# Gate matmuls on quarters of the array, and four orders changed, in an eight-core convolution kernel

## Chip, cores and metric

The kernel runs on the 8 cores of one Trainium2 chip, one image of the batch per core. All cores run the same program and do not talk to each other. The metric is the device time in microseconds (us) of the slowest core; lower is better.

## What is computed

The input is x of shape (8, 64, 64, 16). Two blocks follow each other. In the first, a small convolution gives each pixel an angle; features are averaged along the direction of that angle and across it (9 taps each, bilinear); a two-layer gate on these averages scales x. The second block is a spectral one: layer norm, projection, 2D FFT, a GELU layer on the spectrum, inverse FFT, residual; then layer norm, projection, depthwise convolution, GELU, projection, residual.

```python
# block 1, x: (8, 64, 64, 16)
h = relu(conv3x3(x, w3) + b3)
theta = pi * sigmoid(conv1x1(h, w1) + b1)
tan = oriented_pool(x, cos(theta), sin(theta))      # mean of 9 bilinear samples
nor = oriented_pool(x, -sin(theta), cos(theta))
r = relu(conv1x1(concat(tan, nor), wr) + br)
a_tan, a_norm = split(sigmoid(conv1x1(r, we) + be))
x = (a_tan + a_norm) * x
# block 2
F = fft2(ln(x, g1, b1) @ w_te + b_te)
fc = gelu(concat(F.re, F.im) @ w_fc + b_fc)
x1 = x + ifft2(complex(fc)).re @ w_tp + b_tp
d = gelu(depthwise3x3(ln(x1, g2, b2) @ w_fe + b_fe, w_dw) + b_dw)
out = x1 + d @ w_fp + b_fp
```

## The kernel before

Each engine has its own hand-written instruction list, one function per engine; semaphores tie the lists together. There is no scheduler: the order of the work on an engine is the order of the code. `mm` (line 910) issues every matmul but one, `copy` (line 552) every plain copy of ScalarE (ACT), so many rows of the trace show the line of the helper. PSUM, the accumulators that TensorE (PE) writes, has eight banks of 512 fp32 per partition.

The work goes through these stages:

1. Angle and taps. PE convolves, ACT and VectorE (DVE) make sine, cosine and the tables of hat weights. `far(n)` (four calls on ACT) writes |n - distance| into PSUM, and DVE's `hat(n)` reads it back.
2. Turned tiles. For 19 offsets (`TILES`) PE makes a shifted feature tile of 128 x 512 in one bank: `from_tangent(s)` reads the lower 64 rows, `from_normal(s - 1)` the upper 64 rows, so two tiles are under way at once. The table `TURNED_BANKS` gives the bank of each tile. ACT's `keep(s)` copies the first 12 tiles out (`kept`), DVE multiplies each tile by its weight (`prod`), and PE folds the products into bank 0 (`folded`). Tile 6 takes the bank of tile 2, so PE waits for `keep(2)` ahead of it; GpSimd (POOL) makes the sums that the tiles read.
3. Gate. ACT copies the folded sum to `part`; PE transposes it (`rT_ps`), ACT and DVE apply relu (`rT`), PE multiplies by the block-diagonal gate weights onto a bias that ACT wrote earlier (`gate_ps`, bias in two copies), ACT takes tanh per half of the columns (`tg`), and DVE makes x2 = (sum of the two gates) * x, per half two instructions (lines 831 and 833).
4. Norm. DVE sums x2 (line 836), PE spreads the mean (`ln_ps`), DVE centres, ACT squares, DVE sums, PE multiplies again (`root_ps`). POOL makes `x2b` = x2 + bias in two halves (line 548), each as soon as its half of x2 is there; PE adds x2b to the output accumulators (`residual`), four channels of it ahead of the `root_ps` matmul.
5. Spectrum. Y, F, FT, G, Z, P are the steps of the transforms; after each, ACT copies half 0 out and DVE half 1 (`results`). ACT's GELU makes G; PE multiplies into `Z_ps`; ACT and DVE each copy four pieces of Z out (`Z_out`); PE's P matmuls wait for all of them. ACT loads the table of Abs_reciprocal_sqrt ahead of its four copies of Z, by a one-element activation into `touch` (line 660).
6. Tail. The second norm, the depthwise convolution in five pieces (`convolved(0..4)`), a GELU per piece on ACT (line 683), the last projection per piece (`project(0..4)`), the bias (line 411, DVE for pieces 0, 1, 2, 4 and ACT for piece 3), and three output transfers from SyncE's queue (SP), each waiting for the pieces that it carries.

`keep_clock(n)` issues n matmuls on zeros, which fill waits of PE.

The order on PE in the tail, which a sentence can hardly say:

```python
convolved(2)
project(0)
project(1)
pe.wait_ge(S("zT_late"), 2)
convolved(3)
convolved(4)
project(2)
project(3)
pe.wait_ge(S("y_sb0"), 2)
project(4)
```

Of the kernel before, what the change touches and what calls it, by code (L numbers as in the profile page):

```python
# [7 lines left out]
F32 = mybir.dt.float32  # L8
ALU = mybir.AluOpType
ACT = mybir.ActivationFunctionType  # L10
# [254 lines left out]
def oriented_mixer(nc, win_in, img_in, zeros_in, edges_in, front_in, place_in, turn_in, late_in, masks_in, spec_in, out,  # L265
                   front_at, place_at, turn_at, late_at, masks_at, spec_at):
    with ExitStack() as ctx:
# [5 lines left out]
        def S(name):  # L273
            if name not in sems:
                sems[name] = ctx.enter_context(nc.semaphore(name))
            return sems[name]
# [5 lines left out]
        def K(name):  # L282
            for at, tile in ((front_at, front_sb), (place_at, place_sb), (turn_at, turn_sb), (late_at, late_sb), (masks_at, masks_sb), (spec_at, spec_sb)):
                if name in at:
                    r, c, n = at[name]
                    return tile[0:r, c:c + n]
            raise KeyError(name)
# [57 lines left out]

        bank = [ctx.enter_context(nc.psum_tensor(f"bank{i}", [P, BANK], F32)) for i in range(8)]
        acc, gate_ps = bank[0], [bank[6], bank[1]]
        conv_ps, z_ps, ends_ps, proj_ps = bank[5][:, 0:4 * W], bank[5][:, 4 * W:5 * W], bank[5][:, 5 * W:5 * W + 2 * DEPTH], bank[6]
# [13 lines left out]
        far_ps = {1: taps_of(3, 0, 4), 2: taps_of(1, 0, 3), 3: taps_of(3, 0, 2), 4: taps_of(3, 4, 1)}  # L362
        rT_ps = [bank[2], bank[5]]
        ln_ps = [bank[4][:, 64 * j:64 * j + 64] for j in range(2)]
# [89 lines left out]
        def _(pl):  # L454
# [89 lines left out]

            for h in range(2):
                half = slice(32 * h, 32 * h + 32)
                pl.wait_ge(S("x2_made"), h + 1)
                pl.tensor_tensor(x2b[:, :, half].rearrange("p c x -> p x c"), x2[:, half, :], K("b_tp").unsqueeze(1).to_broadcast([P, W // 2, CH]), ALU.add).then_inc(S("x2b_made"), 1)

        @block.scalar  # L550
        def _(act):
# [37 lines left out]
            def keep(s):  # L589

                act.wait_ge(S("turned_ps"), s + 1)
                copy(kept[:, s, :], turned_ps[s][:, :]).then_inc(S("kept_sb"), 1)
# [10 lines left out]
            far(2)  # L603
            keep(0)
            act.wait_ge(S("hats_made"), 1)
            far(3)
            far(4)
            for s in range(1, KEPT):
                keep(s)
                if s == SIDE_FROM:  # L610
                    act.wait_ge(S("side_t_made"), 1)
                if s >= SIDE_FROM:
                    side_far(s - SIDE_FROM - T, s - SIDE_FROM - T + 1)
# [5 lines left out]

            for h, last in enumerate((17, 15)):  # L620
                act.wait_ge(S("prod_made"), 2 + PRODUCTS.index(last))
                copy(gate_ps[h][:, :].rearrange("p (x n) -> p x n", x=W // 2), K("be").unsqueeze(1).to_broadcast([P, W // 2, 2 * CH])).then_inc(S("gate_bias"), 1)
            act.wait_ge(S("masks_loaded"), 16)
# [10 lines left out]
            for h in range(2):  # L634
                act.wait_ge(S("gate_ps"), h + 1)
                act.activation(tg[:, 32 * h:32 * h + 32, :, :].rearrange("p x s c -> p (x s c)"), gate_ps[h][:, :], ACT.Tanh, scale=0.5).then_inc(S("tg_sb"), 1)  # L636

# [18 lines left out]
            for q in range(2):  # L656
                for n, h in enumerate((1, 0)):
                    act.wait_ge(S("G_ps"), 2 * q + n + 1)
                    act.activation(G[:, q, h, :], G_ps[q][h][:, :], ACT.Gelu, bias=K("b_fc")).then_inc(S("G_sb"), 1)  # L659
            act.activation(touch[:, :], clock_zeros[:, 0:1], ACT.Abs_reciprocal_sqrt, bias=1.0)  # L660
            for q in range(2):
                act.wait_ge(S("Z_ps"), q + 1)
                for ri in range(2):
                    Z_out(copy, q, 1, ri).then_inc(S("Z_sb1"), 1)
            results(act, copy, 0, "P", P_out)
            piece = [slice(16 * p, 16 * p + 16) for p in range(2)]
# [242 lines left out]
        def _(pe):  # L909
# [141 lines left out]
            gate_w = K("gate").rearrange("k (h n) -> k h n", h=2)  # L1051
            keep_clock(KEEP_PART[0], bank[7])
            for half in range(2):
# [4 lines left out]
                ins.then_inc(S("rT_ps"), 1)  # L1058
            keep_clock(KEEP_PART[1], bank[7])
            for q in range(4):  # L1060
                if q % 2 == 0:
                    pe.wait_ge(S(f"rT_sb{q // 2}"), 1)
                for h in range(2):
                    ins = mm(gate_ps[q // 2][64 * h:64 * h + 64, 256 * (q % 2):256 * (q % 2) + 256], rT[:, q, :], gate_w[:, h, :], False, True)
                if q % 2 == 1:
                    ins.then_inc(S("gate_ps"), 1)
# [12 lines left out]
            pe.wait_ge(S("spec_loaded"), 16)  # L1079
            keep_clock(KEEP_NORM[0], bank[5])  # L1080
            pe.wait_ge(S("ln0_sum"), 1)
            mm(ln_ps[0], K("half_mean"), st[:, 0, :]).then_inc(S("ln0_ps"), 1)
            keep_clock(KEEP_NORM[1], bank[5])
            pe.wait_ge(S("dcrow_sb"), 1)
            pe.wait_ge(S("x2b_made"), 2)
            residual(0, range(0, 4))
# [140 lines left out]
            project(0)  # L1227
            project(1)
            pe.wait_ge(S("zT_late"), 2)
            convolved(3)  # L1230
            convolved(4)
            project(2)
            project(3)
# [22 lines left out]
```

## Time and profile before

| what | value |
|---|---|
| time, median of 3 runs | 87.51 us (87.25 to 87.53) |
| time of the profiled execution | 87.25 us |
| its span, slowest core (core 4) | 85.5 us |
| spans of the eight cores | 84.4 to 85.5 us |
| mean granted clock of TensorE, by core | 0.992 to 0.998 |
| PE busy | 77.0 us (90%), 950 instructions |
| DVE / ACT / POOL busy | 46.3 / 38.8 / 27.9 us |
| chain that ended last, by engine | PE 69%, DVE 9%, ACT 9%, DMA 5% |

The span runs from the first to the last instruction of a core; the time has 1.75 us more, which lie outside of it. "The chain" follows the work back from the last instruction to what released it, and so tells which waits set the end. A busy PE is not PE at its peak. A matmul in fp32 shows as two records in a row's count.

### The profile page before, as it was taken

The numbers are of one execution on the slowest core, as the hardware profiler recorded it, in microseconds if no ns is written. First come the engines' busy times: TensorE is split into PE (matmuls) and PEld (weight loads), VectorE is DVE, ScalarE is ACT, GpSimd is POOL, SyncE is SP. The second block draws the span as 40 slices with busy tenths as digits, with TensorE's granted clock in tenths as the row PEclk, the third lists the DMA queues.
The fourth block names the chain that finished last, engine by engine and source line by source line (L and its number), as shares of the span: only waits on it lengthen the run. The fifth ranks groups of instructions, "written<-read, shape, count | busy, mean of one in ns | idle before, by whom it ended". The sixth has DMA issues, their size and how long they took to land.

```text
span 85.5 us, 2269 instructions; the slowest of 8 cores (84.4 to 85.5 us)
## 1 busy us (share of the span) xinstructions
PE 77.0 (90%) x950; PEld 51.9 (61%) x950; DVE 46.3 (54%) x120; ACT 38.8 (45%) x84; POOL 27.9 (33%) x52
## 2 busy tenths in 40 slices
PE   5998999999999999999999689997993999899940
PEld 5964975535563523334576578995392969677610
DVE  0000597799999999992014877564052157603440
ACT  4202138496799404001046638254799146831320
POOL 7100069978996499906500700000000000000000
PEclk9999999999999999999999999999999999999998
DMA  0997840250000000000000000000000000000012
GB/s 10 244 132 235 279 178 6 32 87 0 0 12 0 0 0 0 8 0 0 0 0 0 0 4 12 0 0 0 8 0 0 8 0 0 8 0 0 0 61 61
DMA packets 2437, 2.96 MB, mean 35 GB/s; under 512 B 1181, under 2 KB 1693, under 8 KB 2427
## 3 DMA queue, kind: packets, MB, share of 16 engines
q1 hardware_dynamic: 2283, 2.73, 13.0%
q8 instruction: 7, 0.11, 0.6%
q10 hardware_dynamic: 144, 0.09, 0.5%
q14 instruction: 3, 0.02, 0.1%
HBM read 2.54 MB, written 0.28 MB: 33 GB/s over the span
## 4 chain that ended last, share of the span: by engine, by line
PE 69%; DVE 9%; ACT 9%; DMA 5%; issue 3%; DVEq 1%; SPq 0%; ACTq 0%
PE bank L910 68%; DMA win<-in_win 5%; ACT prod L552 3%; DVE x L833 2%; ACT L660 2%; ACT prod L659 1%; DVE kept L831 1%; DVE st L890 1%; DVE st L852 1%; DVE st L836 1%; PE bank L1117 1%; ACT prod L636 1%; ACT hid L560 1%; DVE prod L411 1%; DVE kept L886 1%
## 5 line engine op out<-in xcount | busy, mean ns | idle before, releaser
L910 PE MATMUL bank<-near_diff,turn_c 64*64 64x512 f32 x60 | 16.6, 595 | 0.0
L910 PE MATMUL bank<-near_sum,turn_c 64*64 64x512 f32 x60 | 16.6, 594 | 0.0
L910 PE MATMUL bank<-clock_zeros 128*128 128x128 f32 x74 | 13.0, 328 | 1.0 <-DVE clock_zeros L696 1.0
L910 PEld LDWEIGHTS bank<-clock_zeros 128*128 128x128 f32 x74 | 11.0, 229 | 2.6 <-issue 1.2
L910 PEld LDWEIGHTS bank<-near_sum,turn_c 64*64 64x64 f32 x60 | 6.4, 132 | 6.5 <-issue 4.8
L910 PE MATMUL bank<-prod,place_c 128*64 128x512 f32 x40 | 9.2, 600 | 0.0
L552 ACT ACTIVATE prod<-bank 128x256 f32<-128x256 f32 (+1 forms) x14 | 5.7, 414 | 6.4 <-PE bank L910 4.3
L810 DVE TENSOR_TENSOR prod<-kept,bank 128x512 f32<-128x512 f32 x12 | 7.8, 677 | 0.0
L910 PE MATMUL bank<-near_sum,place_c 64*64 64x512 f32 x16 | 7.4, 602 | 0.1
L552 ACT ACTIVATE kept<-bank 128x512 f32<-128x512 f32 x12 | 6.8, 594 | 1.4 <-PE bank L910 1.4
L910 PE MATMUL bank<-projp,turn_c 64*64 64x512 f32 x16 | 7.3, 605 | 0.0
L910 PE MATMUL bank<-spec_c,prod 128*64 128x64 f32 (+1 forms) x192 | 5.5, 222 | 1.4 <-ACT prod L552 1.4
L910 PEld LDWEIGHTS bank<-near_diff,turn_c 64*64 64x64 f32 x60 | 6.5, 132 | 0.0
L910 PEld LDWEIGHTS bank<-spec_c,prod 128*64 128x64 f32 (+1 forms) x192 | 5.2, 128 | 1.7 <-issue 1.6
L910 PEld LDWEIGHTS bank<-prod,place_c 128*64 128x64 f32 x40 | 2.6, 136 | 4.9 <-issue 4.0
L910 PE MATMUL bank<-zT,cw 128*128 128x256 f32 (+1 forms) x20 | 4.5, 357 | 0.1
L910 PE MATMUL bank<-spec_c,kept 128*64 128x32 f32 (+1 forms) x96 | 4.6, 241 | 0.0
L476 POOL TENSOR_TENSOR near_sum<-projp 128x512 f32<-128x512 f32 x1 | 1.3, 1260 | 8.9 <-ACT projp L552 8.9
L910 PEld LDWEIGHTS bank<-spec_c,kept 128*64 128x64 f32 x96 | 4.0, 137 | 0.3
L810 DVE TENSOR_TENSOR prod<-bank,weights 128x512 f32<-128x512 f32 x6 | 4.1, 681 | 0.0
L473 POOL TENSOR_TENSOR near_diff<-projp 128x512 f32<-128x512 f32 x3 | 3.8, 1275 | 0.0
L472 POOL TENSOR_TENSOR near_sum<-projp 128x512 f32<-128x512 f32 x3 | 3.8, 1270 | 0.0
(178 smaller groups left out, 133.9 us busy)
## 6 DMA issues: line engine op xcount, KB each, us to landing
late_w<-in_late SPq DMA_DIRECT2D x1, 656.0 KB, 8.1
spec_c<-in_spec SPq DMA_DIRECT2D x1, 482.0 KB, 7.2
win<-in_win SPq DMA_DIRECT2D x2, 198.0 KB, 4.0
turn_c<-in_turn SPq DMA_DIRECT2D x1, 256.0 KB, 6.4
img<-in_img SPq DMA_DIRECT2D x1, 256.0 KB, 6.5
border<-border_scratch SPq DMA_DIRECT2D x2, 72.0 KB, 3.1
out<-prod SPq DMA_DIRECT2D x1, 128.0 KB, 1.8
out<-prod SPq DMA_DIRECT2D x2, 64.0 KB, 2.0
```

What stands on the lines that cost most here:

```text
L411: return op(dst, src, bias=K("b_fp")[rows, :], **how) if how else op(dst, src, K("b_fp")[rows, :], None, ALU.add)
L472: pl.tensor_tensor(near_sum[:, n - 1, :], shifted(n), shifted(-n), ALU.add).then_inc(S("far_added"), 1)
L473: pl.tensor_tensor(near_diff[:, n - 1, :], shifted(n), shifted(-n), ALU.subtract).then_inc(S("far_added"), 1)
L476: pl.tensor_tensor(near_sum[:, 0, :], shifted(1), shifted(-1), ALU.add).then_inc(S("next_added"), 1)
L552: copy = lambda dst, src, **kw: act.activation(dst, src, ACT.Copy, **kw)
L560: act.activation(hid[:, :, :].rearrange("p j y -> p (j y)"), conv_ps, ACT.Relu, bias=K("b3")).then_inc(S("hid_sb"), 1)
L636: act.activation(tg[:, 32 * h:32 * h + 32, :, :].rearrange("p x s c -> p (x s c)"), gate_ps[h][:, :], ACT.Tanh, scale=0.5).then_inc(S("tg_ ...
L659: act.activation(G[:, q, h, :], G_ps[q][h][:, :], ACT.Gelu, bias=K("b_fc")).then_inc(S("G_sb"), 1)
L660: act.activation(touch[:, :], clock_zeros[:, 0:1], ACT.Abs_reciprocal_sqrt, bias=1.0)
L810: v.tensor_tensor(pixels(prod[:, 1 + s, :]), pixels(turned), by_channel(weight), ALU.mult).then_inc(S("prod_made"), 1)
L833: v.scalar_tensor_tensor(out=x2[:, half, :], in0=sq[:, half, :], scalar=0.5, in1=img[:, half, :], op0=ALU.mult, op1=ALU.mult).then_inc(S(" ...
L910: mm = lambda o, l, rhs, start=True, stop=True: pe.matmul(o, l, rhs, start=start, stop=stop, skip_group_check=True)
```

## The change

The gate's eight matmuls of 128 rows by 256 columns become sixteen of 64 rows by 128 columns: the weights are block-diagonal, so the lower 64 rows give the first 128 of the 256 columns and the upper rows the others. Each half of the rows writes a bank of its own, so a half of the gate lies in two banks (6 and 7, then 4 and 5) and its tanh reads both; all eight banks become one PSUM tensor, so that one instruction can. The bias goes out as four copies instead of two, and waits for the last product of DVE. `rT_ps[1]` and three `keep_clock` calls move to other banks.

Four orders change: `keep(1)` and `keep(2)` go ahead of `far(3)` and `far(4)`; `x2b` is one instruction behind the second half of x2; the table load goes behind the four copies of Z; `project(2)` goes ahead of `convolved(3)`.

```diff
-        bank = [ctx.enter_context(nc.psum_tensor(f"bank{i}", [P, BANK], F32)) for i in range(8)]
-        acc, gate_ps = bank[0], [bank[6], bank[1]]
+        psum = ctx.enter_context(nc.psum_tensor("psum", [P, 8, BANK], F32))
+        bank = [psum[:, i, :] for i in range(8)]
+        acc, gate_ps = bank[0], [psum[:, b:b + 2, 0:256] for b in (6, 4)]
...
-        rT_ps = [bank[2], bank[5]]
+        rT_ps = [bank[2], bank[3]]
...
-            for h in range(2):
-                half = slice(32 * h, 32 * h + 32)
-                pl.wait_ge(S("x2_made"), h + 1)
-                pl.tensor_tensor(x2b[:, :, half].rearrange("p c x -> p x c"), x2[:, half, :], ...)
+            pl.wait_ge(S("x2_made"), 2)
+            pl.tensor_tensor(x2b[:, :, :].rearrange("p c x -> p x c"), x2[:, :, :], ...)
...
-            keep(0)
+            for s in range(3):
+                keep(s)
             act.wait_ge(S("hats_made"), 1)
             far(3)
             far(4)
-            for s in range(1, KEPT):
+            for s in range(3, KEPT):
...
-            for h, last in enumerate((17, 15)):
-                act.wait_ge(S("prod_made"), 2 + PRODUCTS.index(last))
-                copy(gate_ps[h] ..., K("be") ...).then_inc(S("gate_bias"), 1)
+            act.wait_ge(S("prod_made"), 1 + len(TILES))
+            for h in range(2):
+                for u in range(2):
+                    ins = copy(gate_ps[h][:, u, :] ..., K("be") ...)
+                ins.then_inc(S("gate_bias"), 1)
...
-                act.activation(tg[...], gate_ps[h][:, :], ACT.Tanh, scale=0.5).then_inc(S("tg_sb"), 1)
+                act.activation(dst, by_bank(gate_ps[h]), ACT.Tanh, scale=0.5).then_inc(S("tg_sb"), 1)
...
-            act.activation(touch[:, :], clock_zeros[:, 0:1], ACT.Abs_reciprocal_sqrt, bias=1.0)
             for q in range(2):
                 act.wait_ge(S("Z_ps"), q + 1)
                 for ri in range(2):
                     Z_out(copy, q, 1, ri).then_inc(S("Z_sb1"), 1)
+            act.activation(touch[:, :], clock_zeros[:, 0:1], ACT.Abs_reciprocal_sqrt, bias=1.0)
...
                 for h in range(2):
-                    ins = mm(gate_ps[q // 2][64 * h:64 * h + 64, 256 * (q % 2):256 * (q % 2) + 256], rT[:, q, :], gate_w[:, h, :], False, True)
+                    for u, rows in enumerate((lower, upper)):
+                        ins = mm(gate_ps[q // 2][64 * h:64 * h + 64, u, 128 * (q % 2):128 * (q % 2) + 128], rT[rows, q, :], gate_w[rows, h, 128 * u:128 * u + 128], False, True)
...
             project(0)
             project(1)
+            project(2)
             pe.wait_ge(S("zT_late"), 2)
             convolved(3)
             convolved(4)
-            project(2)
             project(3)
```

The order of the instructions shows three places. First ACT in the spectrum, before (`bank` is the PSUM tile, `prod` holds Z here, the rows of 128x256 copy P out):

```order
L660 ACT_TABLE_LOAD
L660 ACTIVATE touch<-clock_zeros 128x1
L552 ACTIVATE prod<-bank 64x8x16x2 [waits Z_ps]
L552 ACTIVATE prod<-bank 64x8x16x2
L552 ACTIVATE prod<-bank 128x256 [waits P_ps] x2
```

and now (`psum` is the PSUM tile):

```order
L664 ACTIVATE prod<-psum,late_w 128x512 [waits G_ps] x4
L552 ACTIVATE prod<-psum 64x8x16x2 [waits Z_ps]
L552 ACTIVATE prod<-psum 64x8x16x2
L669 ACT_TABLE_LOAD
L669 ACTIVATE touch<-clock_zeros 128x1
L552 ACTIVATE prod<-psum 128x256 [waits P_ps] x2
```

The load with its `touch` moved from ahead of the four copies of Z (the two rows of them come twice) to between them and the copies of P.

Second ACT in the turned tiles, before (`kept` is written by `keep`, the rows that read `tab` are `far`):

```order
L587 ACTIVATE bank<-tab,place_c 128x384
L552 ACTIVATE kept<-bank 128x512 [waits turned_ps]
L587 ACTIVATE bank<-tab,place_c 128x256 [waits hats_made]
L587 ACTIVATE bank<-tab,place_c 128x128
L552 ACTIVATE kept<-bank 128x512 [waits turned_ps] x8
```

and now:

```order
L587 ACTIVATE psum<-tab,place_c 128x384
L552 ACTIVATE kept<-psum 128x512 [waits turned_ps] x3
L587 ACTIVATE psum<-tab,place_c 128x256 [waits hats_made]
L587 ACTIVATE psum<-tab,place_c 128x128
L552 ACTIVATE kept<-psum 128x512 [waits turned_ps] x6
```

Two evictions moved from behind `far(3)` and `far(4)` to ahead of them.

Third PE in the tail, before (`zT,cw` is `convolved`, `prod,late_w` is `project`):

```order
L910 MATMUL bank<-zT,cw 128x256 [waits dd_sb,zT_late]
L910 MATMUL bank<-prod,late_w 64x256 [waits dd_sb] x2
L910 MATMUL bank<-zT,cw 128x128 [waits zT_late]
L910 MATMUL bank<-prod,late_w 64x256 [waits dd_sb]
L910 MATMUL bank<-prod,late_w 64x128 [waits dd_sb]
L910 MATMUL bank<-prod,late_w 64x128 [waits dd_sb,y_sb0]
```

and now:

```order
L915 MATMUL psum<-zT,cw 128x256 [waits dd_sb,zT_late]
L915 MATMUL psum<-prod,late_w 64x256 [waits dd_sb] x3
L915 MATMUL psum<-zT,cw 128x128 [waits zT_late]
L915 MATMUL psum<-prod,late_w 64x128 [waits dd_sb]
L915 MATMUL psum<-prod,late_w 64x128 [waits dd_sb,y_sb0]
```

The third projection, with its wait for the third GELU, moved ahead of `convolved(3)`, `convolved(4)` and what they release.

## Rows read from the trace of the kernel before

**Rows 1.** Chain of the slowest core: start us, us, what.
```profile
19.12 26.21 PE bank L910 x200
...
51.06 6.12 PE bank L910 x124
...
63.01 1.28 ACT L660
```

**Rows 2.** Timeline of PE, 7 to 26 us: start, us, engine, line, operation, count.
```profile
16.75 0.59 PE L910 MATMUL bank<-near_sum,turn_c 64*64 64x512 f32 x1
...
18.18 0.59 PE L910 MATMUL bank<-near_sum,turn_c 64*64 64x512 f32 x1
...
18.46 0.59 PE L910 MATMUL bank<-near_sum,turn_c 64*64 64x512 f32 x1
```

**Rows 3.** Timeline of ACT, 7 to 26 us.
```profile
17.20 0.77 ACT L587 ACTIVATE bank<-tab,place_c 128x256 f32<-128x256 f32 x2 [1.29 <-DVE hats L738]
17.91 2.03 ACT L552 ACTIVATE kept<-bank 128x512 f32<-128x512 f32 x4
```

**Rows 4.** Timeline of DVE, 7 to 26 us.
```profile
18.66 0.61 DVE L738 TENSOR_SCALAR hats<-bank 128x256 f32<-128x256 f32 x2
```

**Rows 5.** Timeline of PE, 26 to 50 us.
```profile
40.27 1.09 PE L910 MATMUL bank<-place_c,ends 128*64 128x64 f32 x16
...
44.22 1.95 PE L910 MATMUL bank<-late_w,rT 128*64 128x256 f32 x16
```

**Rows 6.** Timeline of DVE, 26 to 50 us.
```profile
38.52 0.47 DVE L820 TENSOR_TENSOR ends<-side_r 64x40 f32<-64x40 f32 x2
...
46.51 0.42 DVE L833 SCALAR_TENSOR_TENSOR x<-kept,img 128x256 f32<-128x256 f32 x1
...
47.30 0.86 DVE L833 SCALAR_TENSOR_TENSOR x<-kept,img 128x256 f32<-128x256 f32 x1
```

**Rows 7.** Timeline of ACT, 26 to 50 us.
```profile
45.35 0.60 ACT L636 ACTIVATE prod<-bank 128x512 f32<-128x512 f32 x1 [1.06 <-PE bank L910]
```

**Rows 8.** Timeline of PE, 50 to 86 us.
```profile
50.19 0.66 PE L910 MATMUL bank<-spec_c,kept 128*64 128x32 f32 x16
...
59.27 1.09 PE L910 MATMUL bank<-prod,mixw 64*64 64x512 f32 x8 [0.27 <-DVE prod L388]
```

**Rows 9.** Timeline of POOL, 26 to 50 us.
```profile
47.01 0.88 POOL L548 TENSOR_TENSOR kept<-x,late_w 128x256 f32<-128x256 f32 x1 [5.01 <-DVE x L833]
```

**Rows 10.** Timeline of all engines, 60 to 69 us.
```profile
61.62 2.11 PE L910 MATMUL bank<-late_w,prod 128*64 128x64 f32 x64
62.82 1.82 DVE L402 COPY prod<-bank 64x256 f32<-64x256 f32 x4 [3.36 <-PE bank L910]
...
64.10 0.71 PE L910 MATMUL bank<-clock_zeros 128*128 128x128 f32 x4
...
64.52 1.60 ACT L552 ACTIVATE prod<-bank 64x256 f32<-64x256 f32 x4
```

**Rows 11.** Timeline of all engines, 73.5 to 86 us (SPq issues transfers).
```profile
79.55 0.65 PE L910 MATMUL bank<-prod,late_w 128*64 128x256 f32 x4
79.66 0.38 ACT L683 ACTIVATE prod<-bank 128x256 f32<-128x256 f32 x1 [1.50 <-PE bank L910]
...
80.14 1.16 PE L910 MATMUL bank<-zT,cw 128*128 128x128 f32 x8
...
81.22 0.93 PE L910 MATMUL bank<-prod,late_w 128*64 128x256 f32 x6
...
81.91 0.87 DVE L411 TENSOR_SCALAR prod<-bank,late_w 64x256 f32<-64x256 f32 x2 [0.67 <-PE bank L910]
81.95 0.36 ACT L411 ACTIVATE prod<-bank,late_w 64x128 f32<-64x128 f32 x1 [0.34 <-PE bank L910]
...
83.04 0.54 SPq L450 DMA_DIRECT2D out<-prod  x1
```

**Rows 12.** Stretch 61.60:66.26, busy us by engine (count), PEclk, DMA share, GB/s.
```profile
61.60:66.26 4.66, 3.21 (x88) 2.99 (x85) 1.67 (x4) 4.32 (x9) 0.00 (x0) 1.00 0.00 0
```

More of the change, by code:

```diff
@@ L543, in _ @@
                              K("kx_mask").unsqueeze(2).to_broadcast([P, 4, 2 * HID]), ALU.mult).then_inc(S("mixw_made"), 1)
-            for h in range(2):
-                half = slice(32 * h, 32 * h + 32)
-                pl.wait_ge(S("x2_made"), h + 1)
-                pl.tensor_tensor(x2b[:, :, half].rearrange("p c x -> p x c"), x2[:, half, :], K("b_tp").unsqueeze(1).to_broadcast([P, W // 2, CH]), ALU.add).then_inc(S("x2b_made"), 1)
+            pl.wait_ge(S("x2_made"), 2)
+            pl.tensor_tensor(x2b[:, :, :].rearrange("p c x -> p x c"), x2[:, :, :], K("b_tp").unsqueeze(1).to_broadcast([P, W, CH]), ALU.add).then_inc(S("x2b_made"), 1)
         @block.scalar
@@ L617, in _ @@
             act.activation(flat, flat, ACT.Relu, bias=1.0, scale=-1.0).then_inc(S("side_h_made"), 1)
-            for h, last in enumerate((17, 15)):
-                act.wait_ge(S("prod_made"), 2 + PRODUCTS.index(last))
-                copy(gate_ps[h][:, :].rearrange("p (x n) -> p x n", x=W // 2), K("be").unsqueeze(1).to_broadcast([P, W // 2, 2 * CH])).then_inc(S("gate_bias"), 1)
+            act.wait_ge(S("prod_made"), 1 + len(TILES))
+            for h in range(2):
+                for u in range(2):
+                    ins = copy(gate_ps[h][:, u, :].rearrange("p (x n) -> p x n", n=2 * CH), K("be").unsqueeze(1).to_broadcast([P, W // 4, 2 * CH]))
+                ins.then_inc(S("gate_bias"), 1)
             act.wait_ge(S("masks_loaded"), 16)
@@ L635, in _ @@
                 act.wait_ge(S("gate_ps"), h + 1)
-                act.activation(tg[:, 32 * h:32 * h + 32, :, :].rearrange("p x s c -> p (x s c)"), gate_ps[h][:, :], ACT.Tanh, scale=0.5).then_inc(S("tg_sb"), 1)
+                by_bank = lambda a: a.rearrange("p u (q n) -> p u q n", q=2)
+                dst = tg[:, 32 * h:32 * h + 32, :, :].rearrange("p (q u x) s c -> p u q (x s c)", q=2, u=2)
+                act.activation(dst, by_bank(gate_ps[h]), ACT.Tanh, scale=0.5).then_inc(S("tg_sb"), 1)
             def norm():
@@ L1051, in _ @@
             gate_w = K("gate").rearrange("k (h n) -> k h n", h=2)
-            keep_clock(KEEP_PART[0], bank[7])
+            keep_clock(KEEP_PART[0])
             for half in range(2):
@@ L1058, in _ @@
                 ins.then_inc(S("rT_ps"), 1)
-            keep_clock(KEEP_PART[1], bank[7])
+            keep_clock(KEEP_PART[1])
             for q in range(4):
@@ L1079, in _ @@
             pe.wait_ge(S("spec_loaded"), 16)
-            keep_clock(KEEP_NORM[0], bank[5])
+            keep_clock(KEEP_NORM[0])
             pe.wait_ge(S("ln0_sum"), 1)
@@ L1084, in _ @@
             pe.wait_ge(S("dcrow_sb"), 1)
-            pe.wait_ge(S("x2b_made"), 2)
+            pe.wait_ge(S("x2b_made"), 1)
             residual(0, range(0, 4))
```

## The prediction

> **What bounds the kernel now.** I read the chain of waits first, then timelines engine by engine where the change touches it. Up to the gate the chain is one piece of PE: it restarts at 19.12 us and runs 26.21 us without a releaser from another engine [rows 1]. From there on, short steps alternate between DVE, ACT and PE, and what shortens any step on it comes off the end. Ahead of 19.12 PE's own work is not touched. The one long step that is not arithmetic is the table load on ACT at 63.01, 1.28 us, itself on the chain [rows 1]. All eight cores run the same list, with chains alike, so core 4 stands for them.
>
> **Evictions.** PE's two streams of turned tiles run in steps of 0.43 us (the upper rows' 16.75, then two steps between 17.6 and 18.46; the lower rows' last at 18.18) [rows 2]. The lower stream would go on at 18.18 + 0.43 = 18.61, but tile 6 starts only at 19.12, where the chain shows the restart. Its bank is that of tile 2, whose eviction is the second of the four that ACT runs back to back from 17.91 (2.03 / 4 = 0.51 apart, so it ends near 18.95) [rows 3]. Behind `keep(0)` ACT had waited for the hats and made `far(3)` and `far(4)`, 17.20 to 17.97 [rows 3], while tile 2 was complete at 16.75 + 0.59 = 17.34 [rows 2]. Now `keep(2)` can run 17.37 to 17.97, and tile 6 starts at 18.61: **0.50 us** off the lower stream, and off the upper one too, since its next tile follows tile 6. Bounds: 0.23 (the upper stream alone, 19.12 less 18.46 + 0.43) and 0.55. What pays: `far(3)` and `far(4)` end 0.65 later, at 18.62. DVE takes their result up at 18.66 [rows 4], so it loses under 0.1 us, and it has slack: PE reaches DVE's last piece for the folds at 40.27 [rows 5], 39.77 after the gain, and DVE ends it at 38.99 [rows 6]. The later evictions wait for PE's tiles, 0.86 us apart, and ACT needs 0.5 to 0.9 for each.
>
> **Bias of the gate.** It now waits for DVE's last product, before 38.52 [rows 6]. Four copies at 0.60 at the most (the price of twice the columns) [rows 7] end by 40.9. PE needs them behind its folds, which go on past 40.27 + 1.09 [rows 5]. Behind the copies stands only `dcrow`, needed in the norm. Nothing.
>
> **Gate.** Before, 16 records of 256 columns start at 44.22 [rows 5]; a half is eight of them, two at a time at half of the 0.43 us that 512 columns take [rows 2]: 0.85 us. Tanh starts at 45.35 [rows 7], 0.28 behind that. Now a half has 16 records of 128 columns on four quarters. That quarters run at once is seen in the spectrum: 8 records of 512 columns on 64 x 64 in 1.09 us [rows 8], where one alone takes 0.43, so four at a time. Four at a time, 16 x 0.107 / 4 = 0.43 us. The floor of a short record is seen in the Z matmuls, 64 in 2.11 us [rows 10], 0.033 each: 16 make 0.53. I take 0.45: the first tanh starts **0.40 us** earlier (bounds 0 and 0.42). The second follows it directly and ends near 46.15, before DVE's third step asks for it (46.93 less 0.4, by the row at 46.51) [rows 6]. The tanh over two banks has as many elements; I leave it at 0.60 [rows 7].
>
> **Residual copy.** DVE's multiplication into x2 takes 0.42 us for the first half and 0.86 for the second [rows 6]. It is the same instruction, but the second runs while POOL copies the first half of x2 from 47.01 to 47.89 [rows 9], and ends 0.27 after POOL does. With one copy behind the second half, POOL is idle there: **0.44 us** off the chain (bounds 0.3 and 0.44). POOL's single copy of 512 takes at the most 2 x 0.88 = 1.76 us. PE asks for it at 50.19 [rows 8], 2.03 us behind x2. If it came later, `root_ps` would be late behind it on PE's queue, microsecond for microsecond. DVE's next instructions read one operand or PSUM; the next with two from SBUF come behind `root_ps`.
>
> **Table load.** Four copies of Z on ACT start at 64.52 and end at 66.12; DVE's four end at 64.64 [rows 10]. PE's clock matmuls fill up to 64.81 [rows 10], and P waits for ACT alone. Without the load ahead, ACT starts at 63.01 [rows 1]; the second half of Z is there at 61.62 + 2.11 = 63.73 [rows 10], so ACT ends at 63.73 + 2 x 0.40 = 64.55 or so. DVE's 64.64 ends last: **1.47 us** off, so that P starts where the clock matmuls end. The load then runs 64.6 to 65.9 and its one-element activation to 66.1 (the 0.23 from the load's end to 64.52). Half of P, as many records as half of Z, is ready at 64.8 + 1.05 + 0.2 = 66.05, the second half near 67.0: hidden, with no slack for the first half and 0.5 for the second. Bounds: ACT and DVE had copied Z almost in turn, and no row shows them doing so together. If they took turns throughout, the copies would end at 62.82 + 1.82 + 1.60 = 66.24 and the gain would be nothing; I take the full one, as the two engines read different partitions, and at 81.9 us both read one bank at once, ACT in 0.36 us and DVE's two in 0.87 [rows 11], with no visible price.
>
> One rule of the Trainium skill speaks against this move (page "ScalarE: Activation LUTs", section "What ACT_TABLE_LOAD costs"): a switch of tables costs about 1283 ns of load and about 1380 ns of draining, 2.66 us in all. By it the load would end near 67.3, and this term would be 0.5 instead of 1.47. The row at 63.01 shows 1.28 us and, 0.23 behind its end, the first copy; the draining is seen in no row here.
>
> **Projection.** The third projection needs the third GELU, which ends at 79.66 + 0.38 = 80.04 [rows 11]; the first two projections end near then too, so it waits for nothing. But it uses 64 columns of the array alone: two projections side by side take 0.65 with 0.16 to 0.2 of tail [rows 11], so it costs 0.43 to 0.55 ahead of `convolved(3)`, which moves from 80.14 [rows 11] to about 80.6. Its results come later by as much: the last projection ends at 81.22 + 0.93 = 82.15 before [rows 11], near 82.63 now. Before, DVE's bias of piece 4 stood behind that of piece 2 (two of them 81.91 to 82.78) [rows 11], and SP issued the last transfer at 83.04. Now piece 2 is done earlier, and piece 4 needs 0.36 from 82.63: 83.0. One queue is swapped for another: **0** (bounds 0.15 lost or 0.2 won).
>
> **Sum.** 0.50 + 0.40 + 0.44 + 1.47 + 0 = 2.81 us. Against the profiled execution's 87.25 (span 85.5) that gives 84.44; this execution is 0.26 below the median, from which the sum is 84.70. I say 84.6. The gains add, since they lie one behind the other on the chain.
>
> **Rivals.**
> - The quarters do not run together when records are short: the gate gains nothing, 85.0. For it, sixteen instructions replace eight; against it, the row at 59.27. 0.10.
> - Copies of Z slow each other where they overlap: half of 1.47 is lost, 85.3. 0.08.
> - The load takes longer behind copies than behind a GELU. With the length of one more load, 1.28, ACT's first copy of P starts at 67.4 and its second ends 1.0 late: 85.6. 0.05. This is the case that the rule of the Trainium skill gives.
> - The tail is late by the whole length of the third projection: 85.05. For it, `convolved(4)`, its GELU and last projection stand in line; against it, SP's issue at 83.04 hides it. 0.08.
> - The change doesn't do what it says: tile 6 waited for something else than its bank. Gain of 0.5 lost, 85.1. 0.05.
> - Slower: PE idles longer ahead of the norm, with a shorter gate in front of the same clock matmuls, and its clock falls from 2.4 to 1.2 GHz. The 6.12 us from 51.06 [rows 1] would double: 84.5 + 6.1 = 90.6. It decides once more than 2.8 us of PE's work fall to the lower level. Against it, in 61.60 to 66.26 PE was busy 3.21 of 4.66 us and the grant stayed 1.00 [rows 12], and the idle time ahead of the norm stays about as it is, since gate and x2 move together. 0.04.
> - Gains and losses cancel: 0.02.
>
> **Numbers.** The forecast has 0.58, with a range of its own of 84.0 (all upper bounds, 0.2 won in the tail) to 85.2. With the rivals that lose half a microsecond to one, 84.0 to 85.6 holds all but some 0.1 to 0.15, as two may meet. About 0.3% (0.26 us) is what a measurement can tell from no change. Faster: 0.58 + 0.10 + 0.08 + 0.05 + 0.08 + 0.05 = 0.94; the same 0.02; slower 0.04.
>
> **What would show it.** Right: the load behind the copies of Z and P right behind the clock matmuls, 1.5 us earlier against G's GELU; DVE's two multiplications into x2 equal at 0.42; a first tanh 0.7 us behind the first gate matmul; no gap ahead of tile 6; the last transfer issued as long behind `convolved(2)` as before. Wrong: copies of Z or P longer than 0.45 us, `x2b` released after PE asks, `convolved(3)` more than 0.6 us later, or a grant below 1.00 anywhere behind 19 us.

## The result, and the profile after

| | before | changed | predicted |
|---|---|---|---|
| time, median (lowest to highest) | 87.38 us (87.23 to 87.53), 4 runs | 84.92 us (84.73 to 85.04), 4 runs | 84.6 (84.0 to 85.6) |
| profiled execution / its span | 87.25 / 85.5 us | 85.04 / 83.2 us | |
| `hid` to the end of the span, eight cores | 77.62 to 77.73 us | 75.15 to 75.22 us | |

The ratio is 0.9717, with an interval of 0.9687 to 0.9746: faster by 2.46 us, where 2.81 were forecast. The interval is 0.26 us wide on either side, so the 0.35 us between the two lie just outside of it, and the experiments go after them.

How long a core takes to its first activation (`hid`, line 560) differs by 1 us from core to core in both kernels (6.74 to 7.77 us before, 7.13 to 8.03 after). I therefore count from the start of `hid`, and compare six stretches between marks that both traces have. Within one kernel the eight cores then agree to 0.04 us, but for the last stretch (0.08, as the span's end is read to 0.1 us):

| stretch (us) | before | changed | gain | forecast |
|---|---|---|---|---|
| 1 `hid` to the first gate matmul | 36.44 | 35.89 | 0.55 | 0.50 |
| 2 to the first tanh | 1.13 | 0.74 | 0.39 | 0.40 |
| 3 to the end of x2 | 2.81 | 2.38 | 0.43 | 0.44 |
| end of x2 to the first GELU of G | 12.19 | 12.20 | 0 | 0 |
| 4 to the first P matmul | 5.88 | 4.42 | 1.46 | 1.47 |
| P to the start of `convolved(2)` | 12.23 | 12.23 | 0 | 0 |
| 5 to the issue of the last transfer | 4.55 | 4.62 | -0.07 | 0 |
| 6 to the end of the span | 2.39 to 2.46 | 2.68 to 2.75 | -0.30 | not costed |

**Evictions.** In the changed kernel's timeline of PE (start us, us, engine, line, operation), the lower stream's tile 6 now follows its neighbour in step:

```profile
18.43 0.59 PE L915 MATMUL psum<-near_sum,turn_c 64*64 64x512 f32 x1
...
18.86 0.59 PE L915 MATMUL psum<-near_sum,place_c 64*64 64x512 f32 x1
18.86 0.59 PE L915 MATMUL psum<-projp,turn_c 64*64 64x512 f32 x1
```

18.43 + 0.43 = 18.86: the gap ahead of 19.12 [rows 1, 2] is gone. ACT's timeline says why: the copy of tile 2 (17.64) runs ahead of the two `far` (18.13), where they stood the other way round [rows 3].

```profile
17.64 0.60 ACT L552 ACTIVATE kept<-psum 128x512 f32<-128x512 f32 x1 [0.39 <-PE psum L915]
18.13 0.77 ACT L587 ACTIVATE psum<-tab,place_c 128x256 f32<-128x256 f32 x2
```

The chain of waits has one piece of PE from 8.55 us to the gate, where it restarted at 19.12 before [rows 1]:

```profile
8.55 36.08 PE psum L915 x343
44.66 0.61 ACT prod L641
```

**Gate and x2.** Timeline of all engines around the gate:

```profile
43.92 1.10 PE L915 MATMUL psum<-late_w,rT 64*64 64x128 f32 x32
44.66 1.09 ACT L641 ACTIVATE prod<-psum 128x512 f32<-128x512 f32 x2 [0.67 <-PE psum L915]
...
45.81 0.42 DVE L838 SCALAR_TENSOR_TENSOR x<-kept,img 128x256 f32<-128x256 f32 x1
...
46.61 0.42 DVE L838 SCALAR_TENSOR_TENSOR x<-kept,img 128x256 f32<-128x256 f32 x1
...
47.11 1.33 POOL L548 TENSOR_TENSOR kept<-x,late_w 128x512 f32<-128x512 f32 x1 [5.21 <-DVE x L838]
...
49.06 0.66 PE L915 MATMUL psum<-spec_c,kept 128*64 128x32 f32 x16
```

The first tanh stands 0.74 behind the first gate matmul (1.13 in [rows 5, 7]). DVE's two multiplications into x2 take 0.42 each; the second took 0.86 beside POOL's copy [rows 6, 9]. POOL's single copy ends at 48.44, 0.62 ahead of PE's matmuls on x2b.

**Table load.** Timeline of all engines from G to the first copies of P:

```profile
61.66 1.82 DVE L404 COPY prod<-psum 64x256 f32<-64x256 f32 x4 [3.33 <-PE psum L915]
61.86 1.64 ACT L552 ACTIVATE prod<-psum 64x256 f32<-64x256 f32 x4
...
62.94 0.71 PE L915 MATMUL psum<-clock_zeros 128*128 128x128 f32 x4
63.52 1.28 ACT L669 ACT_TABLE_LOAD   x1
...
63.65 2.08 PE L915 MATMUL psum<-spec_c,prod 128*64 128x64 f32 x64
64.81 0.20 ACT L669 ACTIVATE touch<-clock_zeros 128x1 f32<-128x1 f32 x1
64.83 0.42 DVE L393 COPY prod<-psum 128x256 f32<-128x256 f32 x1 [1.35 <-PE psum L915]
65.03 0.39 ACT L552 ACTIVATE prod<-psum 128x256 f32<-128x256 f32 x1
```

P starts where the clock matmuls end. The eight copies of Z, now together on ACT and DVE, take 1.64 and 1.82 us, against 1.60 and 1.82 apart [rows 10]. The load follows the last copy within 0.02 us and takes 1.28; the activation behind it starts at once. ACT takes up P 0.20 later than DVE, and that stays hidden: P to `convolved(2)` is 12.23 in both kernels.

The Trainium skill (page "ScalarE: Activation LUTs", section "What ACT_TABLE_LOAD costs") has about 1283 ns of load and about 1380 ns of draining for each switch. The first figure is the row's; of the second nothing shows here: from the end of the last copy to the activation behind the load there are 1.31 us in all.

**Tail.** Timeline of all engines from `convolved(2)` on (SPq issues transfers):

```profile
75.89 1.13 PE L915 MATMUL psum<-zT,cw 128*128 128x256 f32 x4
...
76.95 1.19 PE L915 MATMUL psum<-prod,late_w 128*64 128x256 f32 x6
...
78.07 1.16 PE L915 MATMUL psum<-zT,cw 128*128 128x128 f32 x8
...
79.15 0.93 PE L915 MATMUL psum<-prod,late_w 128*64 128x128 f32 x4
...
80.12 0.36 DVE L413 TENSOR_SCALAR prod<-psum,late_w 64x128 f32<-64x128 f32 x1 [0.99 <-PE psum L915]
80.51 0.50 SPq L452 DMA_DIRECT2D out<-prod  x1
```

`convolved(3)` moved back by 0.53 us (2.18 behind `convolved(2)`, 1.65 before). DVE's bias of piece 4 stands alone now and waits for PE, where it stood behind that of piece 2 [rows 11]; the last issue is 0.07 later.

**The end of the program.** Behind the last issue nothing is left but the transfer and the engines' final semaphores. Their rows (all at line 267; first and last start), first of the kernel before:

```profile
L267 POOLq EVENT_SEMAPHORE  x2: 17/17/17, 85.3 to 85.4; - x2
...
L267 SPq EVENT_SEMAPHORE  x1: 17/17/17, 85.4 to 85.4; - x1
```

and of the changed kernel:

```profile
L267 POOLq EVENT_SEMAPHORE  x2: 17/17/17, 82.7 to 83.1; - x2
...
L267 SPq EVENT_SEMAPHORE  x1: 17/17/17, 83.2 to 83.2; - x1
```

POOL's two last instructions stand 0.1 us apart before and 0.4 after, and all engines wait for the second. No part of the prediction had costed this.

### The profile page after: what moved, and what is told of

The parts are those of the page before. It is cut to its first block, busy times and chain, and to the rows that moved or that the text cites. A ratio compares the mean times of both kernels' runs of the same rounds, so it can differ in the third digit from the quotient of the medians.

```text
span 83.2 us, 2302 instructions; the slowest of 8 cores (82.3 to 83.2 us)
## 1 busy us (share of the span) xinstructions
PE 76.5 (92%) x966; PEld 51.9 (62%) x966; DVE 45.7 (55%) x120; ACT 39.2 (47%) x86; POOL 27.6 (33%) x51
## 4 chain that ended last, share of the span: by engine, by line
PE 81%; DVE 9%; ACT 4%; issue 2%; DVEq 0%; ACTq 0%
PE psum L915 80%; ACT prod L552 1%; DVE x L838 1%; DVE kept L836 1%; DVE st L895 1%; DVE st L857 1%; DVE st L841 1%; PE psum L1123 1%; ACT prod L641 1%; ACT hid L560 1%; DVE st L887 1%; DVE kept L891 1%; DVE prod L393 1%; DVE prod L390 1%; DVE kept L852 1%
## 5 line engine op out<-in xcount | busy, mean ns | idle before, releaser
L915 PE MATMUL psum<-near_sum,turn_c 64*64 64x512 f32 x60 | 16.1, 593 | 0.0
L915 PE MATMUL psum<-near_diff,turn_c 64*64 64x512 f32 x60 | 16.1, 593 | 0.0
L915 PE MATMUL psum<-clock_zeros 128*128 128x128 f32 x74 | 13.0, 328 | 1.0 <-DVE clock_zeros L701 1.0
L915 PEld LDWEIGHTS psum<-clock_zeros 128*128 128x128 f32 x74 | 11.0, 229 | 2.3 <-DVE clock_zeros L701 1.0
L915 PE MATMUL psum<-prod,place_c 128*64 128x512 f32 x40 | 9.2, 600 | 0.0
L552 ACT ACTIVATE prod<-psum 128x256 f32<-128x256 f32 (+1 forms) x14 | 5.8, 418 | 4.9 <-PE psum L915 2.8
L552 ACT ACTIVATE kept<-psum 128x512 f32<-128x512 f32 x12 | 7.1, 598 | 2.0 <-PE psum L915 1.9
L815 DVE TENSOR_TENSOR prod<-kept,psum 128x512 f32<-128x512 f32 x12 | 7.8, 678 | 0.0
L915 PE MATMUL psum<-near_sum,place_c 64*64 64x512 f32 x16 | 7.3, 598 | 0.0
L915 PE MATMUL psum<-projp,turn_c 64*64 64x512 f32 x16 | 7.2, 599 | 0.0
L688 ACT ACTIVATE prod<-psum 128x256 f32<-128x256 f32 (+1 forms) x5 | 1.7, 343 | 5.1 <-PE psum L915 5.1
```

What stands on the lines that cost most here:

```text
L552: copy = lambda dst, src, **kw: act.activation(dst, src, ACT.Copy, **kw)
L688: act.activation(dd[:, PER_PAIR * pair:PER_PAIR * (pair + n)], bank[at][:, col:col + PER_PAIR * n], ACT.Gelu).then_inc(S("dd_sb"), 1)
L815: v.tensor_tensor(pixels(prod[:, 1 + s, :]), pixels(turned), by_channel(weight), ALU.mult).then_inc(S("prod_made"), 1)
L915: mm = lambda o, l, rhs, start=True, stop=True: pe.matmul(o, l, rhs, start=start, stop=stop, skip_group_check=True)
```

## Experiments

Each run gives one time (the last kernel of the table five), beside runs of the kernel before on the same chip (87.45, 87.29, 87.23 and 87.56 us in the four groups). How late the slowest core reaches `hid` moves a single time by as much as most of the effects sought here. What tells the theories apart are the stretches, in us, as medians over eight cores (stretch 6 as a range):

| kernel | 1 | 2 | 3 | 4 | 5 | 6 | `hid` to end | time |
|---|---|---|---|---|---|---|---|---|
| before | 36.44 | 1.13 | 2.81 | 5.88 | 4.55 | 2.39 to 2.46 | 77.66 | 87.38 |
| changed | 35.89 | 0.74 | 2.38 | 4.42 | 4.62 | 2.68 to 2.75 | 75.19 | 84.92 |
| load back | 35.89 | 0.74 | 2.38 | **5.88** | 4.62 | 2.70 to 2.76 | 76.66 | 86.32 |
| evictions back | **36.44** | 0.73 | 2.38 | 4.42 | 4.62 | 2.69 to 2.77 | 75.75 | 85.83 |
| x2b in halves | 35.90 | 0.73 | **2.82** | 4.42 | 4.62 | **2.37 to 2.43** | 75.29 | 84.83 |
| gate back | 35.89 | **1.13** | 2.38 | 4.42 | 4.62 | 2.68 to 2.77 | 75.62 | 85.47 |
| projection back | 35.89 | 0.73 | 2.38 | 4.42 | **4.54** | 2.72 to 2.81 | 75.15 | 84.71 |
| before, load moved | 36.44 | 1.13 | 2.82 | **4.42** | 4.54 | 2.39 to 2.49 | 76.22 | 85.91 |
| memset early | 35.89 | 0.73 | 2.38 | 4.42 | 4.62 | **2.36 to 2.43** | 74.86 | 84.47 |
| memset late | 35.89 | 0.74 | 2.38 | 4.42 | 4.62 | **2.34 to 2.43** | 74.84 | 84.33 |
| gate, other order | 35.89 | **0.79** | 2.38 | 4.42 | 4.62 | 2.71 to 2.78 | 75.25 | 84.91 |
| one quarter | 35.89 | **0.69** | 2.38 | 4.42 | 4.62 | 2.69 to 2.77 | 75.16 | 84.61 |
| before, memset to DVE | 36.44 | 1.13 | 2.81 | 5.88 | 4.54 | **2.76 to 2.81** | 78.03 | 87.27 |
| three edits | 35.89 | 0.73 | 2.38 | 4.42 | **4.14** | **2.12 to 2.32** | 74.19 | 83.97 |

### One part undone at a time

The table load ahead of the copies of Z again:

```diff
+            act.activation(touch[:, :], clock_zeros[:, 0:1], ACT.Abs_reciprocal_sqrt, bias=1.0)
             for q in range(2):
                 act.wait_ge(S("Z_ps"), q + 1)
...
-            act.activation(touch[:, :], clock_zeros[:, 0:1], ACT.Abs_reciprocal_sqrt, bias=1.0)
```

> The changed kernel with the table load back ahead of the four copies of Z, all else as changed. Theory (the load itself was on the chain, and copies of Z by both engines at once cost nothing): from G's first GELU to the first P matmul 5.88 us instead of 4.42, the copies of P no later against P, all other stages as in the changed kernel, time 1.45 us above the changed kernel's. Rival (the load only moved its cost to the copies of P, or part of the gain has another source): the difference is under 1.2 us, and the stretch from P to the second norm gets shorter again. Last transfer issued to span end: 2.69 us as in the changed kernel.

Stretch 4 is 5.88 again and no other stretch moves: 1.46 us are the load's.

`keep(1)` and `keep(2)` behind `far(3)` and `far(4)` again:

```diff
-            for s in range(3):
-                keep(s)
+            keep(0)
...
-            for s in range(3, KEPT):
+            for s in range(1, KEPT):
```

> The changed kernel with keep(1) and keep(2) back behind far(3) and far(4). Theory (tile 6 waits for the bank of tile 2): a gap of 0.5 us ahead of tile 6 on the lower stream, and 36.45 us instead of 35.89 from the first activation of ACT to the first gate matmul, 0.5 to 0.56 later. Rival (only the upper stream's 0.23 counts, the rest is scatter): 0.2 to 0.3. Rival (DVE's tables set the stage): no difference.

Stretch 1 is 36.44 again, and tile 6 has its gap back: on this run's slowest core, the lower stream's neighbour starts at 18.55 and tile 6 at 19.47. 0.55 us are the evictions'.

x2b in two halves again:

```diff
-            pl.wait_ge(S("x2_made"), 2)
-            pl.tensor_tensor(x2b[:, :, :] ..., x2[:, :, :], ...)
+            for h in range(2):
+                half = slice(32 * h, 32 * h + 32)
+                pl.wait_ge(S("x2_made"), h + 1)
+                pl.tensor_tensor(x2b[:, :, half] ..., x2[:, half, :], ...)
```

> The changed kernel with x2b in two halves again, each behind its half of x2. Theory (POOL's copy holds up DVE's multiplication with two operands in SBUF): DVE's second multiplication into x2 takes 0.86 us instead of 0.42, and the stretch from the first tanh to the end of x2 2.81 instead of 2.37; time 0.44 up. Rival (the multiplication was slow for another reason, which the gate's new banks removed): it stays at 0.42 and the time does not change.

DVE's second multiplication takes 0.86 again (stretch 3 longer by 0.44), and yet the time is 84.83, as good as unchanged: stretch 6 is shorter by 0.32, 2.37 to 2.43 as before the change. So the longer end comes with the single copy. Of its 0.44 us only 0.1 reaches the end of the program. This run turned the study to POOL's end.

The gate with its 256 columns, its banks and its bias as before, and the four orders as changed; the edit is the change's own diff of those lines, reversed:

> The changed kernel with the gate as before: eight matmuls of 128 x 256, banks 6 and 1, bias in two copies, clock matmuls in their old banks; the four orders as changed. Theory (quarters halve the stream of a half of the gate): from the first gate matmul to the first tanh 1.13 us instead of 0.74; x2 still 0.42 twice, 2.37 us from tanh to the end of x2; time 0.4 up. Rival (the gain in that stage comes from the bias or the banks): 0.74 to 0.8. On the end of the program: if the sixteen added records on PE are why the stretch from the last transfer's issue to the span's end grew from 2.43 to 2.69 us, it is 2.43 here; if the tail's order or anything else is why, 2.69.

Stretch 2 is 1.13 again: 0.39 us are the gate's. Stretch 6 stays at 2.68 to 2.77, so the sixteen added records of PE are not what makes the end longer.

The third projection behind `convolved(4)` again:

```diff
             project(1)
-            project(2)
...
             convolved(4)
+            project(2)
             project(3)
```

> The third projection goes back behind convolved(4); all else as changed. Theory: its move cost 0.07 us and nothing else. From the start of convolved(2) to the issue of the last transfer 4.55 us (4.62 in the changed kernel), convolved(2) to convolved(3) 1.65 (2.18). Rival A: the move is also what made the stretch from the last issue to the end of the program longer, since PE then ends in another order: that stretch would fall from 2.70 to 2.43. By the theory it stays at 2.68 to 2.76. Time by the theory 0.07 under the changed kernel's, by rival A 0.35 under.

`convolved(3)` comes 1.65 behind `convolved(2)`, and stretch 5 is shorter by 0.07 to 0.08. Stretch 6 stays long, so PE's order isn't its cause. Rival A falls.

The load's move alone, on the kernel before (the change's own two lines):

> The kernel before with the table load behind the four copies of Z, and nothing else. Theory: the move gives its 1.46 us without the other edits: from the start of the first GELU of G to the first P matmul 4.42 us (5.88 before), P to convolved(2) 12.23 as before; last issue to end 2.40 to 2.46, as before, so that hid to the end takes 76.2 us (77.66 before). Rival: part of the 1.46 is owed to the shorter stretches ahead of it; then less than 1.4 us come off here.

4.42, and every other stretch as before: its 1.46 us don't depend on the other edits.

### What makes the end longer

One instruction more on POOL: a memset of one column of a spare tile, near POOL's start in one kernel, as its last instruction in the other.

```diff
             pl.memset(eps[:, :], EPS).then_inc(S("eps_made"), 1)
+            pl.memset(spare[:, :], 0.0)
```

> The changed kernel with one instruction more on POOL: a memset of one column of a spare tile near its start, behind that of eps; nothing reads it. POOL then has as many instructions as before the change, while its last one is still the one copy of x2. In the run with x2b in two halves, the stretch from the last issue to the end of the program was 2.37 to 2.43 us, and in all kernels with one copy it was 2.68 to 2.77. Theory N: what counts is how many instructions POOL has ahead of the end; 2.37 to 2.43 here, while the second multiplication into x2 stays at 0.42; hid to the end 74.87 us (75.19 in the changed kernel). Rival L: what counts is POOL's last instruction (its length, or how long ago it was); 2.68 to 2.77 here, no change in time.

```diff
             pl.tensor_tensor(x2b[:, :, :] ..., ...).then_inc(S("x2b_made"), 1)
+            pl.memset(spare[:, :], 0.0)
```

> The changed kernel with the same spare memset behind the copy of x2, as POOL's last instruction. Theory N (the count): last issue to the end 2.37 to 2.43 us. Rival L (the last instruction's length): 2.43 or less too, as the last one is short. Rival T (how long POOL has had nothing to do, or that it had a wait for each copy): 2.68 to 2.77, as the memset has no wait and ends within 0.2 us of the copy. Together with the early memset: both short speaks for the count, only the late one for the last instruction, neither for the waits.

Both ends are short again, and x2 keeps its 0.42: a useless instruction takes 0.3 us off. The early one leaves POOL's last instruction as it is, so rival L falls with it; theory N holds. POOL's last two stand 0.1 apart, here in the kernel with the early memset:

```profile
L267 POOLq EVENT_SEMAPHORE  x2: 17/17/17, 82.5 to 82.6; - x2
```

The opposite edit, on the kernel before:

```diff
-            pl.memset(eps[:, :], EPS).then_inc(S("eps_made"), 1)
...
             v.memset(clock_zeros[:, :], 0.0).then_inc(S("zeros_made"), 1)
+            v.memset(eps[:, :], EPS).then_inc(S("eps_made"), 1)
```

> The kernel before, with POOL's memset of eps moved to DVE's start: one instruction less on POOL, and nothing else. Theory N (the end of the program is longer once POOL has one instruction less than before the change): last issue to the end 2.68 to 2.77 us instead of 2.40 to 2.46, hid to the end 77.95 us (77.66), and the third packet of the instruction queue q14, at 52 us before, comes in the last two us or behind the last instruction. Rival: the longer end belongs to something that the change alone has (the single copy of x2, its wait); 2.40 to 2.46 here.

Stretch 6 is 2.76 to 2.81, with every other stretch as before. So one instruction less on POOL lengthens the end of either kernel: a copy in the changed one, a memset in the one before. The time of this run, 87.27 us, does not show it: its slowest core reached `hid` after 7.40 us, against 7.77 in the profile of the kernel before.

What goes with it is a packet of an instruction queue. The page's part on DMA queues (packets, MB, share) has, within the span, this row of the kernel before:

```profile
q14 instruction: 3, 0.02, 0.1%
```

and this of the changed kernel:

```profile
q14 instruction: 2, 0.02, 0.1%
```

Its third packet lies past the last instruction. The DMA view of the changed kernel from 80 to 86 us shows it, beside the last output transfer:

```profile
q1 hardware_dynamic: 165, 0.13, 9.5%
q14 instruction: 1, 0.01, 0.5%
```

In the six kernels with a short end (before; before, load moved; halves; both memsets; three edits) no packet of q14 comes behind 53 us on any core, and one comes at 48.3 to 50.3, 1.1 to 1.4 us behind POOL's last instruction. In the eight with a long end that one is missing, and one comes at 82.6 to 86.2, 0.6 to 0.9 us behind the end of the span. (With the memset moved to DVE it is the packet at 50 us that is missing; the one at 52, which I had named, stays.) The distance fits: in the long kernels the packet starts 1.1 to 1.4 us behind the first of the two semaphores. But it starts 0.7 to 1.0 us behind the second, so POOL does not wait until it arrives. That one instruction more or less decides, and that a packet moves with it, was shown; more than one was not tried. That the packet is POOL's, and that asking for it costs the 0.3 us, is argued from their coming together; what POOL does in the 0.3 us stays open.

The Trainium skill (page "Runtime: NRT & Kernel Launch", section "Instruction fetch mechanics") says that an engine's code comes in blocks by DMA, each crossing being "mostly hidden". By the reading above it is hidden here in six kernels and costs 0.3 us in eight; the trace shows only the packets and the longer end.

### Do the quarters run together?

The matmuls of a half in another order, two quarters of x in a row on each quarter of the array:

```diff
-                for h in range(2):
-                    for u, rows in enumerate((lower, upper)):
-                        ins = mm(gate_ps[q // 2][...], rT[rows, q, :], ...)
                 if q % 2 == 1:
+                    for h in range(2):
+                        for u, rows in enumerate((lower, upper)):
+                            for w in (q - 1, q):
+                                ins = mm(gate_ps[q // 2][...], rT[rows, w, :], ...)
```

> The changed kernel with the gate's matmuls of a half in another order: both quarters of x on one quarter of the array follow one another, before the next quarter of the array, instead of the four quarters in turn. Same matmuls, same banks. Theory: the gain of the gate comes from quarters running side by side, and PE takes its records in order, so neighbours on one quarter run one after the other: the first tanh comes 0.85 to 1.13 us behind the first gate matmul, where it is 0.74 in the changed kernel and 1.13 before. Rival: quarters are kept apart however the records stand, or the gain came from the shorter records alone: 0.74 again.

My theory missed: stretch 2 is 0.79, 0.05 more, not 0.85 to 1.13. That left open whether quarters run side by side at all. The next run has one quarter of the array alone; the other three quarters' products are left out.

```diff
-                for h in range(2):
-                    for u, rows in enumerate((lower, upper)):
+                for h in range(1):
+                    for u, rows in ((0, lower),):
```

> The gate's matmuls of one quarter of the array alone: rows 0 to 63, first 64 columns, 4 of the 16, so 4 records in a half instead of 16; the other three quarters' products are left out of the sum. Everything else as in the changed kernel. Theory P (a record of 128 columns takes a quarter 0.107 us, and the four quarters run side by side in whatever order their records stand): the four records of a half take 0.43 us as the sixteen do, and the first tanh comes 0.68 to 0.76 us behind the first gate matmul (0.74 in the changed kernel). Rival F (a record costs PE 0.03 us wherever it runs, so that sixteen make 0.46 and nothing needs to run side by side): 4 x 0.03 + 0.28 = 0.40 us.

Timeline of PE and ACT in that kernel:

```profile
43.52 1.08 PE L915 MATMUL psum<-late_w,rT 64*64 64x128 f32 x8
44.20 1.08 ACT L641 ACTIVATE prod<-psum 128x512 f32<-128x512 f32 x2 [0.62 <-PE psum L915]
```

8 records on one quarter take 1.08 us, 32 on four took 1.10, and the first tanh comes at 0.68 to 0.69. For the first half alone, the timelines of PE up to 44.35 us in the changed kernel and up to 43.95 here show:

```profile
43.92 0.67 PE L915 MATMUL psum<-late_w,rT 64*64 64x128 f32 x16
43.52 0.65 PE L915 MATMUL psum<-late_w,rT 64*64 64x128 f32 x4
```

Sixteen records on four quarters take as long as four on one. So the quarters do run together, and rival F falls. How PE keeps four quarters filled when neighbours stand on the same one stays open.

### A version with three edits

The early memset, the third projection back, and the last two transfers made one, with ACT making the bias of pieces 3 and 4:

```diff
-            sp.dma_start(out[0:64, 256:512], yout[0:64, 256:512]).then_inc(S("y_out"), 16)
-            sp.wait_ge(S("y_sb0"), 4)
-            sp.wait_ge(S("y_sb1"), 1)
-            sp.dma_start(out[64:P, 256:512], yout[64:P, 256:512]).then_inc(S("y_out"), 16)
-            sp.wait_ge(S("y_out"), 48)
+            sp.wait_ge(S("y_sb1"), 2)
+            sp.dma_start(out[:, 256:512], yout[:, 256:512]).then_inc(S("y_out"), 16)
+            sp.wait_ge(S("y_out"), 32)
...
-            y_out(act.activation, act, 3, func=ACT.Identity).then_inc(S("y_sb1"), 1)
+            for i in (3, 4):
+                y_out(act.activation, act, i, func=ACT.Identity).then_inc(S("y_sb1"), 1)
...
-            for i in (0, 1, 2, 4):
+            for i in (0, 1, 2):
```

> The changed kernel with three edits: the spare memset on POOL near its start (last issue to the end 2.4 instead of 2.7 us), the third projection back behind convolved(4) (0.07), and the last two output transfers made one, with the bias of piece 4 on ACT behind that of piece 3, so that DVE's bias of piece 2 stands beside it. By the timeline with the projection back, the last projection ends at 79.25, ACT's second bias would end near 79.8, and the one transfer is issued near 79.85 instead of 80.13: 0.28 more, and one issue of 0.53 less on SP's queue. Theory: 0.32 + 0.07 + 0.28 = 0.67 us under the changed kernel, hid to the end 74.5 us (75.19), time 84.25, ratio to before 0.964. Rival: one transfer over 128 partitions lands later than one over 64, and gives 0.1 to 0.3 of it back: 84.4 to 84.5.

83.97 us (83.71 to 84.07, 5 runs), ratio 0.961 with an interval of 0.959 to 0.9629: faster than both. Timeline of its tail:

```profile
79.14 0.48 DVE L414 TENSOR_SCALAR prod<-psum,late_w 64x256 f32<-64x256 f32 x1 [0.67 <-PE psum L916]
79.18 0.62 ACT L414 ACTIVATE prod<-psum,late_w 64x128 f32<-64x128 f32 x2 [0.34 <-PE psum L916]
79.88 0.34 SPq L451 DMA_DIRECT2D out<-prod  x1
```

The biases run side by side, and the issue comes 4.14 behind `convolved(2)`. Stretch 6 is 0.1 to 0.3 under even the short ends: this issue takes 0.34 where the last of two took 0.50, and lands after 1.7 us where the 64 partitions took 2.0. The rival (a transfer over 128 partitions lands later) falls. Three edits took 1.0 us off (75.19 to 74.19 from `hid` to the end), where 0.67 were expected.

## Why the prediction was right, and where it was not

- **Evictions, 0.50.** 0.55, its upper bound. The mechanism was right (tile 6 in step, undone by one edit). At tile 6 itself 0.52 show (10.83 behind `hid` against 11.35); the rest comes with the next step, 0.45 to 0.48 before and 0.43 after. The upper stream did not gain its 0.50 at once: 0.24 beside tile 6, and over 0.5 two tiles on.
- **Gate, 0.40.** 0.39. Its reason, four quarters at once, was borne out by the run with one quarter; the order of records that I held necessary hardly matters.
- **Residual copy, 0.44.** This is the step that failed. In its own stretch it gave 0.43, for the reason named: DVE's second multiplication no longer runs beside POOL's copy. But "one copy behind the second half" is also one instruction less on POOL, and I costed only what POOL delays and what waits for it, not the instruction stream itself: 0.3 us were lost again at the end of the program. Net, the edit was worth 0.1. The sum took the last stretch for fixed, and no rival named it. That 84.92 us still lies within 84.0 to 85.6 is in part luck: the range was made from the other terms and rivals.
- **Table load, 1.47.** 1.46, alone as well as with the others. Copies of Z side by side cost nothing, so the rivals of slower copies and of a longer load fall.
- **Projection, 0.** 0.07 lost, within its bounds. `convolved(3)` moved by 0.53, near the upper end of 0.43 to 0.55, and the bias of piece 4 then waited for PE and not for DVE.
- **Sum.** 0.55 + 0.39 + 0.43 + 1.46 - 0.07 - 0.30 = 2.46, the measured gain.
- **The other rivals.** No tile waited for something else. The tail was not late by a whole projection. The clock did not fall while PE worked: in the slowest core's stretches from 19 to 30, 45, 60, 75 and 80.1 us the grant is 1.00 each time, and 0.86 behind 80.1, where PE is busy 0.00 us. The page's row of the granted clock (40 slices, 9 is 90% or more) agrees:

```profile
PEclk9999999999999999999999999999999999999997
```

On the residual copy, the Trainium skill (page "SBUF — State Buffer", section "Who interferes with whom") has it that a DVE instruction with two SBUF inputs and a GpSimd instruction that reads SBUF shut each other out. The traces agree: 0.86 us beside the copy, 0.42 without, in every kernel with halves and every one without.

## What to carry to other kernels

Compare two traces by stretches between marks that both have, counted from a mark behind the input transfers: that showed here each term to a few hundredths of a microsecond, where the times scatter by 0.3. An edit that saves an instruction changes that engine's instruction stream, so look at the end of the program too, and test with an idle instruction what a lost 0.3 us hangs on. Work that nothing waits for, as a table load, is worth moving behind the copies that another engine does wait for: the load of 1.28 us took 1.46 us off and stayed hidden.

## What the hardware showed that I had not expected

- A memset that nothing reads, near POOL's start or at its end, shortened the changed kernel by 0.3 us, and taking one away lengthened the kernel before by 0.37 (77.66 to 78.03, both from `hid` to the end).
- PE ran four quarters of the array at once even with four records in a row on each quarter (0.79 against 0.74 us).
- One transfer of 128 KB over 128 partitions was issued faster (0.34 us) and landed sooner (1.7 us) than one of 64 KB over 64 (0.50 and 2.0).
